# Keys, values, scores and the experts' first layer in plain fp32 from half of the PE rows each, instead of stacked high and low fp32r parts

### What is the reference?

```python
a = einsum('bdl,od->blo', x, W1) + b1            # recurrence, 8 steps, both directions
for _ in range(8):
    up   = relu(a + shift_r(up)   @ W2.T + b2)
    down = relu(a + shift_l(down) @ W2.T + b2)
h = relu(x @ W3.T + b3 + shift_r(up) @ W4.T + b4 + shift_l(down) @ W4.T + b4)

y = layernorm(h)                                 # attention, for each head n
kq = (y @ K[n]) @ (y @ Q[n]).T                   # 256 x 256 scores of one sequence
p  = softmax(where(triu, -inf, kq))
h  = h + sum_n (p @ (y @ Vin[n])) @ Vout[n]

z = layernorm(h)                                 # mixture, 2 of 8 experts for each token
w, e = top2(softmax(z @ router.T)); w = w / w.sum()
h = h + z + sum_e w_e * (gelu(z @ w1[e] + b1[e]) @ w2[e] + b2[e])
```

### What was edited?

Splitting into high and low parts is dropped: the normalized rows are written twice, side by side, as plain fp32, so that after the transpose partitions 0 to 63 and 64 to 127 hold the same 64 channels. Each product has 64 rows and is one plain fp32 matmul; two products that use the two halves of the rows, and write different banks, are issued one after the other. The g product makes two heads at once in its 128 output partitions, so that g fills 2 banks instead of 4 with high and low parts. ACT copies one of the two g banks and one of the two value banks and DVE the other. Tiles 0, 1, 2 and 5 of the turned probabilities are copied by ACT and 3 and 4 by DVE (before: 0, 1, 2, 3, 5 and 4). The scores are made in three pairs of tiles instead of six single ones, and the order of the pieces on each engine is new. The causal mask is added by bf16 matmuls of 64 rows, four for each pair of tiles. The copy of the second norm that the experts read moves from ACT to POOL. The experts' first layer is made for two pairs of experts at a time, and the loop over the last chunks is unrolled.

```diff
-A_G, A_V, A_S = 4, 2, 6
+A_S = 6
+PT_ACT, PT_DVE = (0, 1, 2, 5), (3, 4)
+SLOT_HEADS = (0, 2, 4, 6, 1, 3, 5, 7)
...
-        xn = sb("xn", [P, 2, D])
-        rowx = sb("rowx", [P, 2, 2 * D], F32R)
-        xs = [sb(f"xs{q}", [P, L], F32R) for q in range(2)]
-        g_h = sb("g_h", [P, H, L], F32R)
-        g_l = sb("g_l", [P, H, L], F32R)
+        rowx = sb("rowx", [P, 2, 2, D])
+        xs = [sb(f"xs{q}", [P, L]) for q in range(2)]
+        g = sb("g", [P, H // 2, L])
...
         def blocks_of(t):
 
-            return (0, P, 4, 4 * t) if t < 2 else (1, L, 2, 2 * (t - 2))
+            return (0, P, 4, 4 * t) if t < 2 else (1, L, 2, 4 * (t % 2) + 2 * (t // 2 - 1))
+
+        def key_pair(r, use):
+
+            return 2 * ((r + use) % 2)
+
+        def slots_of(tile, t):
+
+            jb = 0 if t < 2 else 1
+            if t < 2:
+                return tile[:, jb, :]
+            a = 2 * (t // 2 - 1)
+            return tile[:, jb, :].rearrange("p (o s) -> p o s", o=2)[:, :, a:a + 2]
 
...
-            def first_parts(b):
-
-                after(pool, n_xn, 2 * b + 2, apart=True)
-                after(pool, xs_mm, b, apart=True)
-                g.tensor_copy(rowx[:, :, D:2 * D], xn[:, :, :]).then_inc(n_high, 1)
-                after(pool, n_high, b + 1)
-                g.tensor_tensor(rowx[:, :, 0:D], xn[:, :, :], rowx[:, :, D:2 * D].bitcast(F32),
-                                ALU.subtract).then_inc(n_low, 1)
+            def keep_ys(b):
+
+                after(pool, ys_copied, b + 1)
+                g.tensor_copy(ysall[:, bass.ds(L * b, L)], ys[:, :]).then_inc(ys_kept, 1)
 
...
                 run(4, gap_exp)
                 run(3, rstd_second)
                 run(2, scale, 5)
-                run(0, first_parts)
                 run(4, routing_rows)
-                for t in range(3):
+                for t in range(2):
                     run(1, scale, t)
                 run(3, base_rows)
-                run(1, scale, 3)
+                run(3, keep_ys)
+                for t in range(2, 4):
+                    run(1, scale, t)
 
...
-            def g_high_part(b, t):
-                after(act, g_mm, A_G * b + t + 1)
-                a.activation(g_h[:, 2 * t:2 * t + 2, :], key_bank[t][:, :].rearrange("p (h l) -> p h l", h=2),
-                             ACT.Copy).then_inc(g_high, 1)
+            def g_copy(b, r):
+                after(act, g_mm, b + 1)
+                a.activation(g[:, 0:2, :], key_bank[key_pair(r, 0)][:, :].rearrange("p (h l) -> p h l", h=2),
+                             ACT.Copy).then_inc(g_act, 1)
 
             def pT_copy(b, t):
                 after(act, pT_mm, A_S * b + t + 1)
                     after(act, pv_mm, b)
                 pT_places(a.copy, t).then_inc(pT_act, 1)
 
-            def v_copy(b, q, t):
-                after(act, v_mm, A_V * b + t + 1)
-                a.activation(vals[q][:, t, :], key_bank[t][:, :], ACT.Copy).then_inc(v_copied, 1)
-
-            def exp_sums(b, t):
+            def v_copy(b, r):
+                after(act, v_mm, b + 1)
+                a.activation(vals[r][:, 0, :], key_bank[key_pair(r, 1)][:, :], ACT.Copy).then_inc(v_act, 1)
+
+            def exp_sums(b, r, t):
 
                 after(act, s_max, A_S * b + t + 1)
                 if t == 0:
                     after(act, s_rec, 3 * b)
                 after(act, pT_mm, A_S * (b - 1) + t + 1)
                 jb, nk, nh, n = blocks_of(t)
+                scores = key_bank[key_pair(r, 2 + t // 2) + t % 2]
                 for i in range(nh):
-                    a.activation(probs[:, t, nk * i:nk * i + nk], key_bank[(t + 2) % 4][:, nk * i:nk * i + nk],
+                    a.activation(probs[:, t, nk * i:nk * i + nk], scores[:, nk * i:nk * i + nk],
                                  ACT.Exp, bias=negmax[:, jb, n + i:n + i + 1],
...
             def ys_copies(b):
                 after(act, ys_mm, b + 1)
+                after(act, ys_kept, b)
                 a.activation(ys[:, :], rout_bank[:, 0:L], ACT.Copy).then_inc(ys_copied, 1)
-                a.activation(ysall[:, bass.ds(L * b, L)], rout_bank[:, 0:L], ACT.Copy).then_inc(ys_copied, 1)
...
-                for t in range(A_G):
-                    run(1, g_high_part, t)
-                run(2, pT_copy, 0)
-                run(1, v_copy, r, 0)
-                run(2, pT_copy, 1)
-                run(1, v_copy, r, 1)
+                run(1, g_copy, r)
                 if fill:
                     h1_part(5)
                     mixed_part(6)
-                for t in range(2, 4):
-                    run(2, pT_copy, t)
-                if isinstance(s, int) and s == B + 1:
-                    chunk(0)
-                run(1, exp_sums, 0)
+                run(2, pT_copy, 0)
+                run(2, pT_copy, 1)
+                run(1, v_copy, r)
                 if fill:
                     h1_part(6)
                     mixed_part(7)
-                run(1, exp_sums, 1)
+                run(1, exp_sums, r, 0)
+                run(1, exp_sums, r, 1)
+                run(2, pT_copy, 2)
+                if isinstance(s, int) and s == B + 1:
+                    chunk(0)
+                run(1, exp_sums, r, 2)
+                run(1, exp_sums, r, 3)
                 run(2, pT_copy, 5)
-                run(1, exp_sums, 2)
                 if isinstance(s, int) and s == B + 2:
                     chunk(1)
                 run(3, ys_copies)
-                run(1, exp_sums, 3)
+                if fill:
+                    h1_part(7)
+                run(0, xs_copy, q)
                 if isinstance(s, int) and s == B + 3:
                     chunk(3)
                 if isinstance(s, int) and s == B + 2:
                     chunk(2)
+                run(1, exp_sums, r, 4)
                 run(4, combT_copy)
-                run(0, xs_copy, q)
-                if fill:
-                    h1_part(7)
-                for t in range(4, 6):
-                    run(1, exp_sums, t)
+                run(1, exp_sums, r, 5)
                 run(2, proj_copy)
 
...
-            def g_low_part(b, t):
-                after(dve, g_high, A_G * b + t + 1)
-                v.tensor_tensor(g_l[:, 2 * t:2 * t + 2, :], key_bank[t][:, :].rearrange("p (h l) -> p h l", h=2),
-                                g_h[:, 2 * t:2 * t + 2, :].bitcast(F32), ALU.subtract).then_inc(g_low, 1)
+            def g_copy(b, r):
+                after(dve, g_mm, b + 1)
+                v.tensor_copy(g[:, 2:4, :], key_bank[key_pair(r, 0) + 1][:, :]
+                              .rearrange("p (h l) -> p h l", h=2)).then_inc(g_dve, 1)
+
+            def v_copy(b, r):
+                after(dve, v_mm, b + 1)
+                v.tensor_copy(vals[r][:, 1, :], key_bank[key_pair(r, 1) + 1][:, :]).then_inc(v_dve, 1)
 
             def pT_copy(b, t):
                 after(dve, pT_mm, A_S * b + t + 1)
-                if t == 4:
+                if t == PT_DVE[0]:
                     after(dve, pv_mm, b)
                 pT_places(v.tensor_copy, t).then_inc(pT_dve, 1)
 
...
             def normed(b, src, mom, s_rstd, rs, o, s_o):
+
                 after(dve, s_rstd, b + 1)
                 for t in range(2):
-                    v.tensor_scalar(o[:, t, :], src(t), mom[:, t, 0:1], rs[:, t:t + 1], ALU.subtract,
-                                    ALU.mult).then_inc(s_o, 1)
-
...
-            def second_high(b):
-                after(dve, r_yn, 2 * b + 2)
-                v.tensor_copy(rowy[:, :, D:2 * D], yn[:, :, :]).then_inc(r_high, 1)
-
-            def second_low(b):
-                after(dve, r_high, b + 1)
-                v.tensor_tensor(rowy[:, :, 0:D], yn[:, :, :], rowy[:, :, D:2 * D].bitcast(F32),
-                                ALU.subtract).then_inc(r_low, 1)
+                after(dve, ys_mm, b)
+                normed(b, lambda t: h2[:, t, :], mom_r, r_rstd, rstd_r, rowy, r_yn)
...
+                    values_weight()
                 run(0, first_stats)
-                run(1, g_low_part, 0)
+                run(1, g_copy, r)
                 run(0, first_moments)
-                for t in range(1, 3):
-                    run(1, g_low_part, t)
                 run(3, residual)
-                run(1, g_low_part, 3)
                 run(3, residual_sum)
                 run(3, second_stats)
                 run(3, second_moments)
-                run(1, score_max, 0)
+                run(1, v_copy, r)
+                run(1, score_max, r, 0)
+                run(0, first_norm)
+                run(1, score_max, r, 1)
                 run(3, second_norm)
-                run(1, score_max, 1)
                 if isinstance(s, int) and s == B + 2:
                     weigh(1, (0, 1))
                 if isinstance(s, int) and s == B + 1:
                     chunk(0)
-                run(0, first_norm)
-                run(3, second_high)
                 run(4, weights_sum)
-                run(3, second_low)
                 run(4, first_weight)
```

(206 more changed lines are left out.)

46 lines of the change are left out of this document (21 added, 25 removed).

### What does the profiler show before the change?

How to read it: one execution, slowest core, us unless ns; L and a number is a source line. 1 busy time by engine, 2 the same in 40 slices (tenths; PEclk the granted TensorE clock), 3 DMA queues, 4 the chain that set the end, 5 groups by cost and what they waited for, 6 DMA issues and landing times.

```text
span 375.4 us, 8167 instructions
## 1 busy us (share of the span) xinstructions
PE 354.8 (95%) x2120; PEld 227.7 (61%) x2136; DVE 279.4 (74%) x780; ACT 295.9 (79%) x897; POOL 182.0 (48%) x308
## 2 busy tenths in 40 slices
PE   5999999998999999999999999999999998899995
PEld 2444445555778767676676676776767765545552
DVE  5798887355697797797977978879779776376663
ACT  2487778479999989889889898898898997355652
POOL 5520000117648758667586685775866756311000
PEclk9999999999999999999999999999999999999999
DMA  8200000000000000000000000000000000000101
GB/s 180 73 0 0 0 0 1 2 1 2 0 3 0 3 0 3 1 2 3 0 0 0 0 0 0 0 0 0 0 0 0 1 1 2 0 16 16 28 23 33
DMA packets 4709, 3.66 MB, mean 10 GB/s; under 512 B 4304, under 2 KB 4432, under 8 KB 4592
## 3 DMA queue, kind: packets, MB, share of 16 engines
q1 hardware_dynamic: 4544, 3.22, 3.6%
q10 hardware_dynamic: 144, 0.20, 0.2%
HBM read 2.37 MB, written 1.05 MB: 9 GB/s over the span
## 4 chain that ended last, share of the span: by engine, by line
PE 54%; DVE 17%; ACT 14%; issue 10%; POOL 2%; DMA 1%; DVEq 1%; another core or an unknown queue 0%; POOLq 0%; ACTq 0%; SPq 0%
PE bank L823 11%; PE bank L886 11%; ACT probs L476 10%; PE bank L809 7%; DVE g_l L600 6%; PE bank L910 4%; PE bank L858 3%; PE bank L818 3%; DVE negmax L621 2%; PE bank L896 2%; PE bank L901 2%; PE bank L897 2%; PE bank L859 2%; DVE yn L635 1%; POOL rstd_r L332 1%
## 5 line engine op out<-in xcount | busy, mean ns | idle before, releaser
L476 ACT ACTIVATE probs<-bank,negmax 128x128 f32<-128x128 f32 (+1 forms) x256 | 105.4, 432 | 6.7 <-DVE negmax L621 6.7
L339 POOL TENSOR_TENSOR probs<-probs,rec 128x512 f32<-128x512 f32 x96 | 98.3, 1040 | 6.5 <-DVE rec L614 6.5
L621 DVE TENSOR_REDUCE negmax<-bank 128x2 f32<-128x512 f32 (+1 forms) x96 | 63.3, 673 | 7.4 <-remote 6.0
L240 ACT COPY pt<-bank 128x512 f32<-128x512 f32 x80 | 47.8, 600 | 11.9 <-PE bank L809 11.9
L809 PE MATMUL bank<-const_w,probs 128*128 128x128 f32 x384 | 54.7, 273 | 1.5 <-ACT pt L240 0.5
L476 ACT ACTIVATION_READ_ACCUMULATOR probs<-bank,negmax 128x1 f32 x256 | 55.8, 218 | 0.0
L858 PE MATMUL bank<-g_h,xs 128*128 128x512 f32 x96 | 48.1, 501 | 2.6 <-ACT probs L476 0.3
L809 PEld LDWEIGHTS bank<-const_w,probs 128*128 128x128 f32 x384 | 45.6, 141 | 6.7 <-issue 1.5
L886 PE MATMUL bank<-pt,vals 128*64 128x256 f32 (+1 forms) x512 | 48.2, 332 | 0.5 <-ACT pt L240 0.5
L823 PE MATMUL bank<-state,tok_w 128*128 128x512 f32 x112 | 48.2, 592 | 0.0
L600 DVE TENSOR_TENSOR g_l<-bank,g_h 128x512 fp32r<-128x512 f32 x64 | 41.4, 670 | 4.6 <-ACT g_h L455 4.6
(11 more groups left out here) (120 smaller groups left out, 642.5 us busy)
## 6 DMA issues: line engine op xcount, KB each, us to landing
out<-presum SPq DMA_DIRECT2D x8, 128.0 KB, 2.0
const_w<-wconst SPq DMA_DIRECT2D x1, 842.0 KB, 11.2
pt<-wheads SPq DMA_DIRECT2D x1, 768.0 KB, 10.0
xrows<-xin SPq DMA_DIRECT2D x1, 448.0 KB, 4.9
tok_w<-wtok ACTq DMA_DIRECT2D x1, 192.0 KB, 3.3
xrows<-xin SPq DMA_DIRECT2D x1, 64.0 KB, 2.4
```

Source lines behind the costliest of these rows:

```text
L240: return copy(pt[:, n:n + nh, cols], prob_bank[t % 2][:, :].rearrange("p (h l) -> p h l", h=nh))
L339: g.tensor_tensor(v, v, rec[:, jb, n:n + nh].unsqueeze(2).broadcast_to([P, nh, nk]), ALU.mult).then_inc(s_scaled, 1)
L476: a.activation(probs[:, t, nk * i:nk * i + nk], key_bank[(t + 2) % 4][:, nk * i:nk * i + nk], ACT.Exp, bias=negmax[:, jb, n + i:n + i + 1] ...
L621: v.tensor_reduce(o, src, AX.X, ALU.max, negate=True).then_inc(s_max, 1)
```

### What were the times without the change?

| | before |
|---|---|
| median of 3 runs | 377.74 us |
| the profiled execution: span | 375.4 us |
| PE busy | 354.8 us (95%) |
| ACT busy | 295.9 us (79%) |
| DVE busy | 279.4 us (74%) |
| POOL busy | 182.0 us (48%) |
| chain that ended last | PE 54%, DVE 17%, ACT 14%, issue 10%, POOL 2% |
| 200 to 250 us of the span | PE busy 48.72 us, ACT 45.31, DVE 40.88, POOL 34.66; granted PE clock 1.00 |
| start of the transposes of rowy on PE in two steps that follow each other | 199.84 and 215.01 us |

### Faster or slower?

Change in run time: +8.5%.

The changed kernel takes 410.26 us (median of 4 runs, 405.87 to 410.82), against 377.48 us of the kernel before beside it: a ratio of 1.085, with a 95% interval of 1.080 to 1.091. It is slower by 32.8 us.

A forecast was written before the change was run, and what follows sets the result against it. PE was taken to bound the attention steps; of 1.7 us less PE work a step, 0.6 us was kept in 15 steps, 9 us, plus 3 us in filling, draining and the chunks, giving 366 us, range 350 to 379.

The forecast's parts named there:

- PE bounds the attention steps: Attention steps: PE is busy 48.7 of 50 us, a step takes 15.2 us, and ACT and DVE have slack.
- Two plain fp32 products over half of the rows each overlap and cost 1.0 us: g and value products: row halves overlap like column halves, so g costs 1.0 us instead of 2.05, values 1.0 instead of 1.15.
- strongest way to a slower kernel: Row halves don't overlap: each pair takes 1.7 us, a step grows up to 2 us, 405 us; slower overall 0.19.
- PE saves 1.7 us of work a step: PE in an attention step: cheaper g, value and score products with their masks take 1.7 us less work.
- PE stalls up to 2 us, and a step still gets 0.6 us shorter: Turn 4 waits for ACT's late copy of turn 2; step 14.2 to 15.2 us, 0.6 us less taken in 15 steps.
- its three terms (0.7, 2.8 and 0.5 us): ACT's way to turn 2's copy: maximum 0.7 us, exponentials 2.8 us, copy 0.5 us; about 4.2 us in all.
- The gain of 0.6 us: Attention steps: 0.6 us less in each of 15 steps, 9 us, after the stall takes back part of the saving.
- The milder slow case: Attention steps: the stall outweighs the saved PE work, 382 us; slower overall 0.19.
- Three us of gain in filling, draining and the chunks: Pipeline filling and draining, where g no longer passes two engines in a row, and the chunks: 3 us less.
- an fp32r pair at 0.57 us: Old products: two fp32r products of 512 columns take about 0.57 us together.

### Why was the prediction wrong?

The forecast was 366 us; the kernel took 410.3. The main cause of the loss is the new order of the copies of the turned probabilities. PE turns six tiles of them a step (turns 0 to 5) through two banks, so turn 4 waits until turn 2 is copied out. ACT now makes the copy of turn 2 behind eight exponentials (and that of turn 5 behind four more). PE stands still for it for 2.0 to 2.5 us in every step, and the granted clock falls to 0.50 behind 14 of the 15 stalls. With the copies of turns 2, 3 and 5 moved ahead and nothing else changed, the changed kernel took 367.0 us; and the kernel before, with the copies of turns 2 and 3 moved behind the same exponentials and no other edit, took 411.4 us.

**PE bounds the attention steps.** Right for the kernel before, where PE was busy for 48.7 of 50 us. It does not hold for the changed one: there PE is busy for 43.0 of 50 us, with 34 us of idle time at one line, and the way over ACT's exponentials and the late copy bounds the step as well.

**Two plain fp32 products over half of the rows each overlap and cost 1.0 us.** Right, though it was taken from products over half of the columns. Two value products of 512 columns start at 205.80 us and the next pair at 206.76. One such product has two records of 512 columns, and 0.96 us for four of them is 0.24 us each, while a record of the plain fp32 products over all rows in the recurrence takes 0.43 us (48.2 us for 112 of them). The Trainium skill, "TensorEngine Tiling (Array Packing)", Tiling Modes, Key Properties, states that different tiles of the array can load weights and multiply in parallel. The trace agrees, with 0.24 us a record for 0.43. The forecast's strongest way to a slower kernel, halves that don't overlap, is thereby ruled out.

**PE saves 1.7 us of work a step.** Right in kind, somewhat too large. From the busy shares between 200 and 250 us, PE works 48.72/50 of 15.14 us, 14.75 us a step, before, and in the run with all three copies early 47.77/50 of 14.07 us, 13.44 us. That is 1.3 us less. In the run with other products in the stall, a step of 15.62 us less the 2.4 us of the stall leaves 13.2 us, which is 1.5 us less.

**PE stalls up to 2 us, and a step still gets 0.6 us shorter.** This is the step that failed. The stall was seen and its place was right, and it measures 2.28 to 2.48 us in the steps from 178 us on (2.03 to 2.18 us in those ahead of them). The forecast set the chain over ACT, from the end of the first scores to the end of the copy, at 4.2 us, though its three terms (0.7, 2.8 and 0.5 us) add up to 4.0, and PE's work beside it at 2.0 us. That is a stall of 2.0 to 2.2 us, already more than the 1.7 us saved; 15.2 less 1.7 plus 2.0 gives a step of 15.5 us, above the upper end of 14.2 to 15.2 us. The gain of 0.6 us took a wait that comes in every step as one that would come in part. In the trace the chain is 4.5 us (208.1 to 212.6) and PE's work beside it 2.25 us. With other products in the stall, so that the clock stays up, a step takes 15.62 us: 0.5 us longer than before, not 0.6 us shorter. The milder slow case, at 382 us, was this mechanism with too small a price.

**What the forecast had no term for: the clock.** Behind the stall the granted clock is 0.50 for a little over 3 us in nearly every step, and eight transposes take 1.91 us for 1.04. Nine products that nobody reads, issued in the stall, took the window from 90 to 300 us from a clock of 0.91 to 0.99, the step from 17.16 to 15.62 us, and the kernel from 410.3 to 393.0 us. So 17.3 us hang on the clock. The Trainium skill, "TensorE: Matmul & The Clock Gate", Part 1, says that the clock gate passes only a share of the pulses according to how busy PE has been recently, and names 1.2 and 2.4 GHz as its two states; the windows of 1 us in this trace show 0.50 and 1.00, and values between them only where the clock falls or rises.

**The sum.** A step grew by 2.02 us: 1.54 us are the clock, by the run with work in the stall, and the other 0.48 us are a stall of 2.4 us less 1.5 us of saved work and the 0.4 us in which PE had stood idle before. The span grew by 32.5 us: 27.5 us between the first and the last transposes of rowy (249.3 us for 221.8), 2.9 us ahead of them and 2.1 us behind them.

**Three us of gain in filling, draining and the chunks.** Wrong for the chunks. The stretch from the first transposes of a finished chunk to the last went from 39.1 us (331.74 to 370.87) to 41.7 us (362.14 to 403.85). In the loop of the kernel before, two pairs of experts take 1.49 us (354.05 to 355.54: four fp32r products and two selector products); after, a pair of plain products and the two selector products take 1.72 us (376.96 to 378.68). The forecast had priced an fp32r pair at 0.57 us from rows that stood behind other work; in a row, such products start 0.23 us apart, and four of them are no dearer than one pair of plain ones at 1.06 us. Early in the filling there was a gain: the second sequence's rows are turned at 81.81 us, for 86.16 before. It was gone again by the first transposes of rowy, at 113.35 us for 110.42, as two of the stalls (2.03 us each) and two falls of the clock lie between.

**Which copies matter.** Moving the copy of turn 2 alone gave 384.7 us, moving that of turn 3 as well 383.4 us, and that of turn 5 as well 367.0 us. The copy of turn 5 was not moved by itself. After the second move the step was 15.18 us, about as before the change: the saved work was handed back in a wait of 1.1 to 1.2 us for the copy of turn 5. Only without that wait did the saving reach the end, with a step of 14.07 us.

What stays open is what decides whether the clock falls. It fell behind 14 of 15 stalls of 2.03 to 2.48 us in the changed kernel, and behind 4 of 15 stalls of 1.96 to 2.65 us in the kernel before with late copies. The length of the stall does not settle it, as in one execution of the latter the clock was at half behind one stall of 2.62 us and at full behind another of 2.62 us. The products around the stall differ between the kernels, over half of the rows and over all rows, but not within one of them. No run here separates the causes.

### What carries over to other kernels?

When a change takes work off the engine that bounds a software pipeline, draw the loop of waits through one step with the new order of each engine before counting the saving: a buffer that comes free only behind another engine's longest stretch (here eight exponentials ahead of one copy of 0.6 us) can hand back all of it. If chain and other work in parallel leave a gap, take the whole gap in every step, set it against the saving, and only then give a range. Then ask what a gap in each step does to TensorE's granted clock; a few products that nobody reads, issued in the gap, measure that price by themselves.

### What did the runs show of the hardware?

- Two plain fp32 products over rows 0 to 63 and 64 to 127, into different banks, take 0.96 us for 512 columns each when others follow, about as fast as the same pair over two halves of the columns (1.01 us, 353.04 to 354.05 in the kernel before).
- One idle time of 2.0 to 2.5 us on PE in each step of 17 us was enough for the granted clock to fall to 0.50 for a little over 3 us, behind 14 of 15 of them in the changed kernel. Waits of 1.4 and 0.8 us in a step of some 15 us left it at 1.00, and so did 11 of 15 waits of 2.0 to 2.65 us in the kernel before with late copies.
- One such fall cost 1.5 us: 17.16 us a step for 15.62 in the changed kernel, and 35.18 us for 33.73 over two steps in the kernel before with late copies.
